# A graph, attention and feed-forward layer on one core: second layer's steps woven between the heads, eight whole steps, six loads in flight

## The chip, the cores and the metric

One core of one Trainium2 chip runs the whole kernel. The metric is device time in microseconds (us) of one execution; before the change it is 191.67 us, the median of three runs (191.62 to 193.46). The profile shows one execution of its own, which took 191.82 us.

## The reference

The input is a block of 128 nodes x 768 features and 4096 edges (src, dst) between the nodes. All is fp32.

- `xn = layernorm(x)`.
- Graph attention, layer 1: for each of 8 heads `h = xn @ W1[:, head]` (768 x 768), two dot products of each row of h with vectors a_src and a_dst give a source and a target score, the score of an edge is `leaky_relu(source + target, 0.2)`, softmax over the edges that end in a node, and the messages are summed. Then `+ b1` and elu (x where positive, exp(x) - 1 elsewhere).
- Layer 2: the 8 x 768 hidden features times W2 (6144 x 768), one head of the same attention, `+ b2`.
- Beside it linear attention: q, k, v from `xn` (12 heads of 64), features `relu(z) + 0.001`, `num / den`, and an output projection.
- `x = x + layer 2 + projection`, then `x + gelu(layernorm(x) @ w_in + b_in) @ w_out`, a feed-forward of width 48.

## The kernel before, in words

**Steps.** A step multiplies the 128 columns of a stationary tile by one 128 x 768 block of weights and adds to a PSUM bank pair `acc`. There are 120 steps in groups: heads 0 to 2 (6 steps each), q, k, v (6 each), heads 3 to 7, layer 2 (48 steps, 6 for each head's hidden block) and the output projection (6). `STEPS`, `FIRST` and `LAST` number them (lines 35 to 42). Three steps share one load of 1152 KB into one of `RAW` = 4 buffers; SyncE issues the loads in order, each once the subtractions or matmuls on the block that it overwrites are done (lines 248 to 262).

**Whole and split steps.** TensorE multiplies fp32 in two ways (`step`, line 659). A whole step uses the raw block (fp32, two passes for each half: four matmul records). A split step uses fp32r, one pass, with each operand parted into a high and a low part: three products, six records. The split costs a cast on ScalarE (`split_hi`, line 310, w_hi) and a subtraction on VectorE (`split_lo`, line 476, w_lo). `WHOLE` (line 52) lists the 22 whole steps; the other 98 are split.

**Order.** No planner runs: every engine goes through the same loop over step numbers i (lines 388, 572, 759), and tables of offsets say in which iteration each small operation stands in that engine's queue. ScalarE casts for step i + 6 and VectorE subtracts for step i + 5 at the end of iteration i. A head's chain is: take h out of PSUM (ScalarE), scores (two dot products, VectorE), row (TensorE), add_scores (ScalarE), maximum (VectorE), exponent (ScalarE), normalise (VectorE), scale_att (ScalarE, line 352), turn_att (TensorE transposes the attention tile, line 711), turned_att (ScalarE), aggregate (TensorE, line 719), add_b1 and elu_exp (ScalarE), elu (VectorE), and hidden_hi and hidden_lo (ScalarE, VectorE), which part the hidden block for layer 2. For heads 0 to 2 maximum stands 6, normalise 7 and turn_att 10 iterations after the head's last step. Head 0 ends with step 5, so its maximum stands in iteration 11, and its transposition on TensorE between steps 15 and 16.

**Edges.** `hot` holds, for 32 groups of 128 edges, one-hot rows of src and dst. GpSimd makes 16 of them (lines 297 to 303), VectorE 48 (`hot_rows`, line 456). After step 10 TensorE multiplies them to a 128 x 128 count of edges (line 692), and in iteration 11 VectorE copies it, derives `absent`, and prepares the bias rows (`counts`, line 487), all ahead of the first maximum.

**Linear attention.** Six pairs of its heads are worked off in small stages that start at the steps in `PAIR_STARTS` (line 79).

**Start.** x lands, VectorE takes mean and variance, GpSimd the power -0.5 (line 300), VectorE normalises in two halves, TensorE transposes six blocks after 13 warm-up products, ScalarE copies xT out of PSUM and step 0 may begin.

Of the kernel before, what the change touches and what calls it, by code (L numbers as in the profile page):

```python
# [5 lines left out]
ALU = mybir.AluOpType  # L6
# [30 lines left out]
STEPS = [(g, j) for g, (_, _, n) in enumerate(GROUPS) for j in range(n)]  # L37
# [14 lines left out]
WHOLE = (0, 1, 2, 3, 4, 7, 8, 9, 10, 12, 13, 15, 18, 22, 24, 28, 30, 36, 48, 58, 64, 65)  # L52
# [29 lines left out]
SRC_BY_POOL, SRC_BEFORE_RSTD = 16, 1  # L82
HOT_BEFORE_LO, HOT_BEFORE_SPLITS, HOT_REST_AT = 10, 19, 2
COUNT_AT, COUNTED_AT = 10, 11
SMALLS_AFTER, VECS_AFTER, FIRST_VECS_AFTER = 3, 4, 2
# [8 lines left out]
def build_gps_layer(nc, x, src, dst, w1, w2, qkv, proj, vectors, b1, rows, pm, w_in, b_in, w_out, out):  # L94
    ctx = ExitStack()
    with ctx:  # L96
# [13 lines left out]
        hid_hi = sb("hid_hi", [P, HEADS * TB, P], F32R)  # L110
        hid_lo = sb("hid_lo", [P, HEADS * TB, P], F32R)
# [18 lines left out]
        diag = sb("diag", [P, P])  # L130
        ident = sb("ident", [P, P])
        ones = sb("ones", [P, P])
        column = sb("column", [P, P], BF16)
# [11 lines left out]
        endf = sb("endf", [P, 2, EC])  # L145
# [7 lines left out]
        minus_half, eps, top, ntop, den, dene, rden = (columns[:, k:k + 1] for k in range(7))  # L153
# [8 lines left out]
        hot = scratch[:, 0:2 * EC * P // 2].bitcast(BF16).rearrange("p (a c n) -> p a c n", a=2, c=EC)  # L162
# [28 lines left out]
        first_landed = [sem(f"first_landed{i}") for i in range(STEPS_PER_LOAD)]  # L191
        x_landed_2 = sem("x_landed_2")
        const_ready, ident_ready, rstd_ready = sem("const_ready"), sem("ident_ready"), sem("rstd_ready")
        hot_src_ready, hot_dst_ready, endf_ready = sem("hot_src_ready"), sem("hot_dst_ready"), sem("endf_ready")
# [6 lines left out]
        diag_ready, row_psum, score_ready = sem("diag_ready"), sem("row_psum"), sem("score_ready")  # L201
# [3 lines left out]
        agg_psum, y_ready, neg_ready, elu_exp_ready = sem("agg_psum"), sem("y_ready"), sem("neg_ready"), sem("elu_exp_ready")  # L205
# [20 lines left out]

        def raw_of(s):
            u = s // STEPS_PER_LOAD
            return raw[:, u % RAW, s % STEPS_PER_LOAD, :]

        def wait_raw(eng, s):

            u = s // STEPS_PER_LOAD
            if u == 0:
                eng.wait_ge(first_landed[s], 16)
            else:
                eng.wait_ge(raw_landed[u % RAW], 16 * (u // RAW + (u % RAW > 0)))
# [5 lines left out]
        def _(sp):  # L243
# [4 lines left out]
            for u in range(LOADS):  # L248
# [9 lines left out]
                if u:  # L258
                    sp.dma_start(raw[:, u % RAW, :, :], weight_view(u)).then_inc(raw_landed[u % RAW], 16)
                else:  # L260
                    for s in range(STEPS_PER_LOAD):
                        sp.dma_start(raw[:, 0, s, :], weight_view(0)[:, s, :]).then_inc(first_landed[s], 16)
# [4 lines left out]
                for c, g in CHAINS:  # L267
                    if u == (FIRST[g] // STEPS_PER_LOAD + VECS_AFTER if c else FIRST_VECS_AFTER):
# [14 lines left out]
        def _(pool):  # L283
            nc.gpsimd.iota(column[:, :], [[1, P]], base=0, channel_multiplier=0,
                           allow_small_or_imprecise_dtypes=True).then_inc(const_ready, 1)
            nc.gpsimd.memset(minus_half[:, :], -0.5).then_inc(const_ready, 1)
            nc.gpsimd.memset(eps[:, :], FEATURE_EPS).then_inc(const_ready, 1)
            nc.gpsimd.memset(ones[:, :], 1.0).then_inc(const_ready, 1)
            nc.gpsimd.memset(row_sb[:, :], 0.0).then_inc(rows_clear, 1)
# [19 lines left out]
        def _(act):  # L309
# [532 lines left out]
```

## Time and profile before

| | |
|---|---|
| median of three runs | 191.67 us |
| profiled execution, whole / span | 191.82 / 190.1 us |
| TensorE busy (matmul) | 180.6 us, 95% |
| weight loads | 160.6 us, 84% |
| VectorE busy | 159.2 us, 84% |
| ScalarE busy | 135.2 us, 71% |
| GpSimd busy | 14.6 us, 8% |
| DMA moved | 55.75 MB, mean 293 GB/s |
| mean granted TensorE clock | 0.994 of 2.4 GHz |

The span runs from the first to the last instruction; the execution's own time is 1.7 us longer. A busy share is an average over the span: TensorE's records overlap each other, so 95% doesn't say that it does useful work for 95% of the time; the distance from one start to the next does. VectorE's and ScalarE's records overlap their neighbours a little too.

### The profile page before, as it was taken

The page shows a single profiled execution, that of the slowest core. Times are in us where ns is not written, and L with a number is a line of the kernel's source. Part 1 is how long each engine was busy: PE and PEld are TensorE (multiplying, and loading weights), DVE is VectorE, ACT ScalarE, POOL GpSimd, SP SyncE. Part 2 cuts the span into 40 slices and gives each one's busy share as a digit, 9 for nine tenths or more (in the row PEclk, how much of TensorE's full clock was granted, in tenths as well). Part 3 has the DMA queues.
Part 4 walks back from the last instruction along what each step waited for, and adds up shares of the span by engine and source line. Part 5 has one row for each costly group of instructions (what it writes and reads, how often), then busy time and mean ns, then how long its engine had stood idle before and what let it go on. Part 6 is the DMA issues. An engine that isn't in the chain of part 4 may idle for free.

```text
span 190.1 us, 3035 instructions
## 1 busy us (share of the span) xinstructions
PE 180.6 (95%) x1057; PEld 160.6 (84%) x1057; DVE 159.2 (84%) x326; ACT 135.2 (71%) x241; POOL 14.6 (8%) x29
## 2 busy tenths in 40 slices
PE   4899999999999999999999999999999999999963
PEld 5757587878889889899897898889998999999741
DVE  1499979969877999999999999999999679988422
ACT  3061536799999964989999998896985497862420
POOL 3699000000000000000000000000000000000010
PEclk9999999999999999999999999999999999999997
DMA  6999999999889999999898878996889986900002
GB/s 192 369 421 357 386 406 400 340 391 335 254 257 311 301 406 414 351 353 367 320 346 328 296 278 268 393 292 219 333 292 409 332 300 234 394 3 0 0 0 83
DMA packets 18802, 55.75 MB, mean 293 GB/s; under 512 B 1450, under 2 KB 2218, under 8 KB 18788
## 3 DMA queue, kind: packets, MB, share of 16 engines
q1 hardware_dynamic: 18356, 55.34, 80.2%
q10 hardware_dynamic: 432, 0.23, 0.4%
q8 instruction: 8, 0.13, 0.3%
q14 instruction: 6, 0.05, 0.1%
HBM read 55.17 MB, written 0.39 MB: 292 GB/s over the span
## 4 chain that ended last, share of the span: by engine, by line
issue 85%; POOL 7%; DMA 3%; PE 2%; DVE 1%; ACT 0%; ACTq 0%; POOLq 0%
POOL scratch L302 6%; DMA ends<-in_dst_dram 3%; PE acc L798 1%; PE small L793 1%; POOLq L96 0%; POOL scratch L298 0%; DVE yt L605 0%; POOL rstd L300 0%; PE wk L621 0%; DVE hf L453 0%; ACT et L430 0%; ACTq L318 0%; ACTq L317 0%; ACT f_hid L433 0%; POOL endf L295 0%
## 5 line engine op out<-in xcount | busy, mean ns | idle before, releaser
L479 DVE TENSOR_TENSOR w_lo<-raw,w_hi 128x768 fp32r<-128x768 f32 x98 | 88.9, 952 | 4.9 <-ACT w_hi L315 4.8
L315 ACT CAST w_hi<-raw 128x768 fp32r<-128x768 f32 x98 | 78.7, 842 | 15.2 <-DMA raw<-in_w_dram 11.1
L684 PE MATMUL acc<-raw,xT 128*128 128x384 f32 x88 | 30.8, 487 | 0.2 <-ACT xT L325 0.2
L684 PE MATMUL acc<-w_hi,xT_hi 128*128 128x384 f32 x88 | 26.0, 376 | 0.0
L684 PE MATMUL acc<-w_hi,hid_hi 128*128 128x384 f32 x96 | 25.7, 349 | 0.0
L684 PE MATMUL acc<-w_hi,hid_lo 128*128 128x384 f32 x96 | 24.4, 335 | 0.0
L684 PE MATMUL acc<-w_lo,hid_hi 128*128 128x384 f32 x96 | 24.4, 335 | 0.0
L684 PEld LDWEIGHTS acc<-raw,xT 128*128 128x128 f32 x88 | 16.1, 191 | 8.4 <-ACT xT L325 0.4
L684 PE MATMUL acc<-w_hi,xT_lo 128*128 128x384 f32 x88 | 22.5, 335 | 0.0
L684 PE MATMUL acc<-w_lo,xT_hi 128*128 128x384 f32 x88 | 22.4, 336 | 0.0
L513 DVE CUSTOM_DVE_ANT_0 qk<-h,vecs 128x768 f32<-128x768 f32 x18 | 17.1, 952 | 0.8 <-ACT h L336 0.8
L684 PEld LDWEIGHTS acc<-w_hi,hid_hi 128*128 128x128 f32 x96 | 16.4, 189 | 1.3 <-issue 1.0
L684 PEld LDWEIGHTS acc<-w_hi,hid_lo 128*128 128x128 f32 x96 | 17.4, 188 | 0.0
L684 PEld LDWEIGHTS acc<-w_lo,hid_hi 128*128 128x128 f32 x96 | 17.3, 188 | 0.0
L684 PEld LDWEIGHTS acc<-w_hi,xT_hi 128*128 128x128 f32 x88 | 15.1, 190 | 2.6 <-issue 0.7
L684 PEld LDWEIGHTS acc<-w_hi,xT_lo 128*128 128x128 f32 x88 | 15.9, 188 | 0.0
L684 PEld LDWEIGHTS acc<-w_lo,xT_hi 128*128 128x128 f32 x88 | 15.9, 188 | 0.0
L365 ACT ACTIVATE yt<-wk,b_sb 128x128 f32<-128x128 f32 x48 | 13.3, 377 | 0.7 <-PE wk L719 0.7
L305 POOL TENSOR_TENSOR rstd<-vpe,columns 128x1 f32<-128x1 f32 x1 | 0.6, 574 | 161.8 <-DVE vpe L449 161.8
L719 PEld LDWEIGHTS wk<-attT,h 128*128 128x128 f32 x96 | 11.9, 191 | 0.5
L719 PE MATMUL wk<-attT,h 128*128 128x128 f32 x96 | 12.0, 275 | 0.0
L302 POOL TENSOR_SCALAR scratch<-column,endf 128x128 bf16<-128x128 bf16 x15 | 11.1, 758 | 0.0
(103 smaller groups left out, 216.0 us busy)
## 6 DMA issues: line engine op xcount, KB each, us to landing
raw<-in_w_dram SPq DMA_DIRECT2D x31, 1152.0 KB, 7.2
vecs<-in_vectors_dram SPq DMA_DIRECT2D x9, 768.0 KB, 5.8
raw<-in_qkv_dram SPq DMA_DIRECT2D x6, 1152.0 KB, 7.6
raw<-in_proj_dram SPq DMA_DIRECT2D x2, 1152.0 KB, 6.0
raw<-in_w_dram SPq DMA_DIRECT2D x3, 384.0 KB, 4.6
out_dram<-yt SPq DMA_DIRECT2D x2, 192.0 KB, 1.9
x_sb<-in_x_dram ACTq DMA_DIRECT2D x1, 192.0 KB, 3.2
x_sb<-in_x_dram SPq DMA_DIRECT2D x1, 192.0 KB, 3.0
```

The source lines that it names most:

```text
L302: last = nc.gpsimd.tensor_scalar(hot[:, 0, c, :], column[:, :], endf[:, 0, c:c + 1], None, ALU.is_equal)
L305: nc.gpsimd.tensor_tensor(rstd[:, :], vpe[:, :], minus_half[:, :], ALU.pow).then_inc(rstd_ready, 1)
L315: nc.scalar.copy(w_hi[:, n % PARTS, :], raw_of(s)).then_inc(hi_done, 1)
L365: last = nc.scalar.activation(yt[:, t * P:(t + 1) * P], block(wk, t), ACT.Identity, bias=b1_sb[:, c, t:t + 1], scale=1.0)
L479: nc.vector.tensor_tensor(w_lo[:, n % PARTS, :], raw_of(s), w_hi[:, n % PARTS, :].bitcast(F32), ALU.subtract).then_inc(lo_done, 1)
L513: return nc.vector.tensor_tensor_reduce(out=qk[:, :], in0=h[:, c % 2, :], in1=vecs[:, a, :], scale=1.0, scalar=0.0, op0=ALU.mult, op1=ALU.add,
L684: last = nc.tensor.matmul(bank[:, a, 0:HALF], left, right[:, a * HALF:(a + 1) * HALF], start=opens and k == 0, stop=closes and k == len(pa ...
L719: last = nc.tensor.matmul(block(wk, t), h[:, c % 2, cols], attT[:, :], start=True, stop=True)
L793: last = nc.tensor.matmul(small[0:HID, 0:P], w_in_sb[:, t, :], et[:, t * P:(t + 1) * P], start=(t == 0), stop=(t == TB - 1))
L798: last = nc.tensor.matmul(acc[1 - G_OUT % 2][:, a, 0:HALF], f_hid[:, :], w_out_sb[:, a * HALF:(a + 1) * HALF], start=True, stop=True)
```

## The change

Weaving: after heads 0 to 2 and q, k, v the order becomes head 3, layer-2 block 0, head 4, block 1, ... head 7, block 4, then blocks 5, 6, 7 and the output. Layer 2 sums in bank pair 1 from step 42 to step 113, all heads from 3 on and the output use bank pair 0. The hidden blocks are kept in three slots instead of eight, and hidden_hi of head c waits until layer 2 has used block c - 3.

```
+RUNS = ([(g, 0) for g in LEAD_IN] + [run for k, g in enumerate(WOVEN) for run in ((g, 0), (G_L2, k))]
+        + [(G_L2, c) for c in range(len(WOVEN), HEADS)] + [(G_OUT, 0)])
+STEPS = [(g, r * TB + j) for g, r in RUNS for j in range(TB)]
+BANK = {g: k % 2 for k, g in enumerate(LEAD_IN)} | {g: 0 for g in WOVEN} | {G_L2: 1, G_OUT: 0}
+HIDDEN = 3
+VECS_AT = [2] + [LAST[g] // STEPS_PER_LOAD + 3 for g in G_HEAD[1:]] + [35]
-RAW = 4
-PARTS = 7
+RAW = 6
+PARTS = 8
-WHOLE = (0, 1, 2, 3, 4, 7, 8, 9, 10, 12, 13, 15, 18, 22, 24, 28, 30, 36, 48, 58, 64, 65)
+WHOLE = (0, 1, 2, 8, 13, 18, 24, 31)
-PAIR_STARTS = (41, 53, 65, 71, 78, 92)
+PAIR_STARTS = (38, 44, 56, 61, 69, 79)
+HOT_RUN, HOT_PAIR, SINGLE_LOADS = 8, 2, 2
+HOT_BEFORE_LO, HOT_AT = 3, (0, 1, 3, 4, 6)
+PIECES = ((0, 1), (1, 3), (3, TB))
```

First steps: loads 0 and 1 are issued as six single blocks. GpSimd makes only constants, `ident` ahead of the clearing of row_sb and of `column`, and the power. VectorE makes all 64 one-hot rows in eight runs of bf16 tensor-tensor comparisons, three before the low part of x, the others in iterations 0, 1, 3, 4 and 6; tiles lie in pairs, so the edge products read every second element. x is normalised, transposed and copied in pieces of one, two and three blocks.

```
-                nc.gpsimd.tensor_scalar(hot[:, 0, c, :], column[:, :], endf[:, 0, c:c + 1], None, ALU.is_equal)
+            def hot_run(n):
+                a, r = n // (EC // HOT_RUN), n % (EC // HOT_RUN)
+                pairs = HOT_RUN // HOT_PAIR
+                like = [P, pairs, P, HOT_PAIR]
...
+                nc.vector.tensor_tensor(hot[:, a, r * pairs:(r + 1) * pairs, :, :], column[:, :, :].unsqueeze(1).broadcast_to(like),
+                                        ends_of_run.unsqueeze(2).broadcast_to(like), ALU.is_equal).then_inc(hot_ready, 1)
-                    last = nc.tensor.matmul(small[:, 0:P], hot[:, 1, c, :], hot[:, 0, c, :],
+                    last = nc.tensor.matmul(small[:, 0:P], hot[:, 1, u, :, k], hot[:, 0, u, :, k],
```

Elu and softmax: b1 is raised by 1 once, so that y + 1 is kept; elu is min(exp(y), 1) against y + 1, by one exponential with bias -1, and hidden_hi and hidden_lo subtract the 1. The maximum comes negated out of a minimum with scale -1, the denominator's epsilon is the reduction's start value, and the row of source scores is a product of a broadcast column with the identity.

```
-                nc.scalar.activation(et[:, :], yt[:, :], ACT.Relu, scale=-1.0).then_inc(neg_ready, 1)
-                act.wait_ge(neg_ready, c + 1)
-                nc.scalar.activation(et[:, :], et[:, :], ACT.Exp, scale=-1.0).then_inc(elu_exp_ready, 1)
+                nc.scalar.activation(et[:, :], yt[:, :], ACT.Exp, bias=minus_one[:, 0:1], scale=1.0).then_inc(elu_exp_ready, 1)
-                nc.vector.tensor_scalar(diag[:, :], ident[:, :], alpha[:, 0:1], None, ALU.mult).then_inc(diag_ready, 1)
-                nc.vector.tensor_scalar(ntop[:, :], top[:, :], -1.0, None, ALU.mult).then_inc(top_ready, 1)
-                link(nc.vector.tensor_scalar(dene[:, :], den[:, :], DENOM_EPS, None, ALU.add))
+                nc.tensor.matmul(plane[:, 0:P], alpha[:, 0:1].broadcast_to([P, P]), ident[:, :],
+                                 start=True, stop=True).then_inc(row_psum, 1)
+                nc.vector.tensor_scalar(b1_sb[:, :, :], b1_sb[:, :, :], 1.0, None, ALU.add).then_inc(bias_ready, 1)
```

## Rows read from the trace of the kernel before

**Rows 1.** Timeline of TensorE: start us, us, engine, line, operation, names, shape, count.
```profile
2.40 5.36 PE L627 MATMUL small<-ones,ident 128*128 128x128 f32 x26 [2.40 <-POOL ident L292]
...
18.42 5.32 PE L684 MATMUL acc<-raw,xT 128*128 128x384 f32 x16
23.58 1.95 PE L692 MATMUL small<-scratch 128*128 128x128 bf16 x32
25.34 0.59 PE L684 MATMUL acc<-w_hi,xT_hi 128*128 128x384 f32 x2
...
30.32 1.45 PE L684 MATMUL acc<-raw,xT 128*128 128x384 f32 x4
31.77 0.33 PE L711 MATMUL plane<-ident,att 128*128 128x128 f32 x1
31.86 0.60 PE L684 MATMUL acc<-w_hi,xT_hi 128*128 128x384 f32 x2
...
155.08 0.51 PE L684 MATMUL acc<-w_hi,hid_hi 128*128 128x384 f32 x2
...
169.64 0.51 PE L656 MATMUL acc<-row_parts,pick 128*128 128x384 f32 x2
...
178.56 2.62 PE L627 MATMUL small<-ones,ident 128*128 128x128 f32 x22
```

**Rows 2.** List of waits: who waited for whom, us in total, times, longest.
```profile
DVE w_lo L479 <- ACT w_hi L315: 4.8, 8, 1.5
...
PE plane L711 <- ACT att L352: 0.6, 2, 0.3
```

**Rows 3.** Windows: us, busy PE, PEld, DVE, ACT, POOL, PEclk, DMA share, GB/s.
```profile
10.00:20.00 10.00, 10.00 (x37) 6.72 (x37) 9.82 (x45) 3.98 (x7) 9.15 (x13) 1.00 1.03 382
...
30.00:34.00 4.00, 4.00 (x24) 3.12 (x23) 3.89 (x10) 2.97 (x6) 0.00 (x0) 1.00 1.02 398
...
188.00:190.00 2.00, 0.00 (x0) 0.00 (x0) 0.00 (x0) 0.00 (x0) 0.00 (x0) 0.50 0.38 134
```

**Rows 4.** Timeline of ScalarE; in brackets its idle time before, and what ended it.
```profile
18.40 0.83 ACT L315 CAST w_hi<-raw 128x768 fp32r<-128x768 f32 x1 [4.17 <-DMA raw<-in_w_dram]
...
22.76 0.83 ACT L315 CAST w_hi<-raw 128x768 fp32r<-128x768 f32 x1 [2.07 <-DMA raw<-in_w_dram]
26.57 0.83 ACT L315 CAST w_hi<-raw 128x768 fp32r<-128x768 f32 x1 [2.98 <-DMA raw<-in_w_dram]
...
31.32 0.40 ACT L352 ACTIVATE att<-score,columns 128x128 f32<-128x128 f32 x1 [0.37 <-DVE columns L540]
```

**Rows 5.** Timeline of VectorE, first normalisation and first head's chain.
```profile
8.08 0.92 DVE L453 TENSOR_SCALAR hf<-x_sb,mv,rstd 128x384 f32<-128x384 f32 x2 [2.77 <-POOL rstd L300]
...
25.57 0.29 DVE L489 COPY count<-small 128x128 f32<-128x128 f32 x1 [0.98 <-PE small L692]
...
29.01 0.29 DVE L529 SCALAR_TENSOR_TENSOR expo<-score 128x128 f32<-128x128 f32 x1
...
29.74 0.95 DVE L479 TENSOR_TENSOR w_lo<-raw,w_hi 128x768 fp32r<-128x768 f32 x1
30.61 0.28 DVE L537 CUSTOM_DVE_ANT_0 score<-expo,count 128x128 f32<-128x128 f32 x1
...
31.20 0.94 DVE L479 TENSOR_TENSOR w_lo<-raw,w_hi 128x768 fp32r<-128x768 f32 x1
```

**Rows 6.** Groups of VectorE: count, busy us, mean ns of one, idle before.
```profile
L460 DVE TENSOR_SCALAR scratch<-column,endf 128x128 bf16<-128x128 bf16 x48 | 8.5, 268 | 0.0
...
L524 DVE TENSOR_SCALAR diag<-ident,alpha 128x128 f32<-128x128 f32 x9 | 2.6, 287 | 0.3
...
L533 DVE TENSOR_SCALAR columns<-columns 128x1 f32<-128x1 f32 x9 | 1.4, 154 | 0.3
L539 DVE TENSOR_SCALAR columns<-columns 128x1 f32<-128x1 f32 x9 | 1.4, 154 | 0.3
```

**Rows 7.** Windows of steps 36 to 65 and of steps 66 to 113.
```profile
61.66:105.89 44.23, 44.23 (x266) 39.56 (x265) 42.57 (x86) 38.01 (x75) 0.00 (x0) 1.00 0.95 351
105.89:169.64 63.75, 63.45 (x396) 61.02 (x395) 59.97 (x87) 51.66 (x82) 0.00 (x0) 1.00 0.83 296
```

More of the change, by code:

```diff
@@ L152, in build_gps_layer @@
         columns = sb("columns", [P, 8])
-        minus_half, eps, top, ntop, den, dene, rden = (columns[:, k:k + 1] for k in range(7))
+        minus_half, eps, ntop, den, rden, minus_one = (columns[:, k:k + 1] for k in range(6))
         mrec = sb("mrec", [P, 2])
@@ L322, in _ @@
             nc.scalar.activation(expo[:, 0:1], ident[:, 0:1], ACT.Exp)
-            for a in range(2):
-                act.wait_ge(xT_psum, a + 1)
-                nc.scalar.copy(xT[:, 3 * a:3 * a + 3, :].rearrange("p t n -> p (t n)"), wk[:, a, 0:HALF]).then_inc(xT_f_ready, 1)
-            nc.scalar.copy(halves(xT_hi[:, :, :].rearrange("p t n -> p (t n)")), blocks(wk)).then_inc(xT_hi_ready, 1)
+            for k, (t0, t1) in enumerate(PIECES):
+                act.wait_ge(xT_psum, k + 1)
+                piece = small[:, 0:P] if k == 0 else wk[:, k - 1, 0:(t1 - t0) * P]
+                nc.scalar.copy(xT[:, t0:t1, :].rearrange("p t n -> p (t n)"), piece).then_inc(xT_f_ready, 1)
+            act.wait_ge(xT_f_ready, len(PIECES))
+            nc.scalar.copy(xT_hi[:, :, :], xT[:, :, :]).then_inc(xT_hi_ready, 1)
             for s in range(LEAD_HI):
@@ L335, in take @@
                     act.wait_ge(agg_psum, c - 1)
[L336 removed]
+                nc.scalar.copy(halves(h[:, c % 2, :]), blocks(acc[BANK[g]])).then_inc(h_ready, 1)
             def add_scores(c):
@@ L626, in keep_warm @@
                 for _ in range(n):
-                    nc.tensor.matmul(small[:, 0:P], ident[:, :], ones[:, :], start=True, stop=True)
+                    nc.tensor.matmul(plane[:, 0:P], ident[:, :], ones[:, :], start=True, stop=True)
             pe.wait_ge(const_ready, 4)
@@ L631, in _ @@
             keep_warm(WARM_START)
-            turn_halves(xn, xn_ready, xT_psum)
+            for k, (t0, t1) in enumerate(PIECES):
+                pe.wait_ge(xn_ready, k + 1)
+                for t in range(t0, t1):
+                    to = small[:, 0:P] if k == 0 else wk[:, k - 1, (t - t0) * P:(t - t0 + 1) * P]
+                    last = nc.tensor.transpose(to, xn[:, t * P:(t + 1) * P], ident[:, :])
+                last.then_inc(xT_psum, 1)
             def stationary(s):
@@ L781, in _ @@
             for a in range(2):
-                last = nc.tensor.matmul(acc[G_OUT % 2][:, a, 0:HALF], attT[:, :],
+                last = nc.tensor.matmul(acc[BANK[G_OUT]][:, a, 0:HALF], attT[:, :],
                                         h[:, HEADS % 2, a * HALF:(a + 1) * HALF], start=False, stop=True)
@@ L797, in _ @@
             for a in range(2):
-                last = nc.tensor.matmul(acc[1 - G_OUT % 2][:, a, 0:HALF], f_hid[:, :],
+                last = nc.tensor.matmul(acc[BANK[G_L2]][:, a, 0:HALF], f_hid[:, :],
                                         w_out_sb[:, a * HALF:(a + 1) * HALF], start=True, stop=True)
```

172 lines of the change are left out of this document (85 added, 87 removed).

## The prediction

> **What bounds the kernel now.** Read first the rows of windows, then the queues one engine at a time. TensorE stands in the table at 95% of the span, but a matmul's recorded duration overlaps the next, so the test is start to start. A split step costs 1.04 us: 14 of them run from 155.08 to 169.64 without a pause. A whole step costs 1.29 us: four, 7 to 10, from 18.42 to 23.58 [rows 1]. From step 0 to the end of the output group TensorE waits twice, 0.6 us together, each time for an attention tile [rows 2]. So nearly everywhere the time is the sum of TensorE's own work, and DMA, VectorE and ScalarE keep just ahead of it.
>
> The first 34 us are narrower. DMA is at 1.03 of its engines from 10 to 20 us and at 1.02 from 30 to 34 [rows 3]; what lands is set by bytes, not by when a load was issued. ScalarE shows the landings, because its casts sit idle until them: load 3 at 18.4, load 4 at 22.7, load 5 at 26.55 us [rows 4]. And the first head's chain is only just in time: edge counts on VectorE from 25.57 to 29.01, then maximum, one subtraction, normalise, ScalarE's scaling done at 31.72, TensorE's transposition at 31.77, step 16 at 31.86 [rows 1, 4, 5].
>
> **The change, part by part.**
>
> *Eight whole steps instead of 22.* Fourteen steps take 0.25 us less of TensorE. The price is 14 casts and 14 subtractions (0.83 and 0.87 us start to start [rows 4, 5]), which lie beside TensorE while its cover of five steps holds. It doesn't hold in one place. Step 15 was whole and read its raw block itself; now it is split, and its subtraction stands in VectorE's queue in iteration 10, ahead of the counts of iteration 11. It cannot run before load 5.
>
> *First steps.* The reciprocal root now has GpSimd to itself. Before, VectorE waited 2.77 us for it and normalised at 8.08 [rows 5]; some 2.1 us of that go, so step 0 starts near 7.7 us instead of 9.8. This is given back: step 6 needs load 2, which lands at 13.4, then a cast and a subtraction, 15.2; step 9 needs load 3, 18.4 + 1.8 = 20.2. More loads in flight and single loads move nothing here, since the 16 engines are full either way. I cost both at nothing; their cover is that saturation.
>
> *Edge rows.* VectorE made 48 rows in 8.5 us, 0.18 us each start to start [rows 6]; now it makes all 64 in eight runs of 1024 columns. No row has such a run. From the subtraction's 0.87 us for 768 columns the upper end is 1.13 us; eight old rows, 1.4 us, bound it on the other side of no gain at all, and four times the 0.2 us of an old row, 0.8, is the lower end. I take 1.13, the nearest kind of operation. The Trainium skill (VectorE: DVE Perf Modes, "What auto-detection actually checks") says that a two-source operation takes its doubled mode if every tensor is 16-bit with step 1, which holds here; an estimate by that page is 0.60 us a run, and the sum below would then be 0.2 us less, 191.8.
>
> VectorE's queue with 1.13: normalisation ends 6.9, cast of the edges 7.05, three runs 10.45, the low part of x 11.3, subtractions 3 and 4 13.05, then run, 5, run, 6, 7, run, run, 9, 10, run, 11, which ends at 23.95; scores of head 0 (1.9) 25.85; 12 and 14 27.6. The cast of 15 is done at 27.4, so subtraction 15 ends at 28.5.
>
> *The chain that moves.* Counts 3.44 us [rows 5] plus 0.1 for the new addition on b1: 32.05. Maximum without its negation, 0.73 - 0.2: 32.6. Subtraction 16, 0.87: 33.45. Normalise without its addition, 0.59 - 0.18: 33.85. To the end of ScalarE's scaling 0.52 (31.20 to 31.72 [rows 4, 5]): 34.4. TensorE transposes and starts step 16 at 34.5, where it started at 31.86: **2.65 us late**. What queues behind: TensorE ends step 15 near 31.2 (29.8 with quick edge rows) and stands before the transposition for 3 to 4.5 us; ScalarE stands before the copy of the turned tile with its casts of steps 20 and on behind it; the issue queue holds the vectors of head 2 until scores of head 1, 36.6 instead of 34.2, which is early enough, since they are wanted in iteration 19.
>
> *From step 16 on* TensorE is the sum again. Less: step 22, 0.25; steps 28, 30, 36, 48, 58, 64 and 65 against the new 31, six, 1.5; the two waits, 0.6, which a later TensorE and shorter chains remove. I cost the row product (a broadcast column as weights instead of a diagonal) at nothing, still two passes of 128 columns. The edge matmuls now read every second element of 32 pairs of tiles, 1.76 us before (23.58 to 25.34); doubled at worst, it lies in the same wait.
>
> *Weaving, three hidden blocks.* Steps 36 to 113 took TensorE 108.0 us, 44.2 + 63.75, and VectorE 102.5 busy [rows 7]. The same work remains. VectorE gains five subtractions, 4.4, and loses about 0.55 per head in diagonal, negation and addition [rows 6], 2.9: 104.0 against TensorE's 106.4, 98%. So TensorE still sets it. Hidden block 7 is finished in iteration 108 for step 108, but VectorE gets there when step 105 or 106 is done: nothing, 0.9 if it is late. The single exponential frees 7 us of ScalarE, which was not the bound. The tail's order is unchanged: nothing.
>
> **Sum** against the profiled execution (191.82 us, span 190.1, which is 0.15 above the median of the runs): + 2.65 - 0.25 - 1.5 - 0.6 = + 0.3, less 0.1 for smaller waits: **192.0 us**. Its own range is 190.5 (quick edge rows and load 5 two us earlier, step 16 at 33.1) to 192.7.
>
> **The rivals.**
>
> *The clock falls in the wait (slower).* At 188 to 190 us, after the last matmul at 186.8, the granted clock is 0.50, 1.2 GHz [rows 3]; in the whole stretch of steps no wait is over 0.4 us. Here TensorE stands for 3 to 4.5 us before step 16. The warm-ups took 0.206 us a record from 2.40 on and 0.119 at 178.56 [rows 1], nearly half speed, for about 4.7 us. If step 16 starts at half speed and needs 3.4 to 4.7 us to recover, half of it is lost, 1.7 to 2.3: **194.0 us**. It decides from the point where the wait is longer than the clock is held. The Trainium skill (TensorE: Matmul & The Clock Gate, "HAM oscillation — how this bites in real kernels") has the same mechanism, a matmul loop whose waits throttle the next burst; by it this rival would be the rule. Against it: TensorE is solidly busy from 20 to about 30 us, and quick work elsewhere may shorten the wait.
>
> *The early part is bound by landings alone (faster).* If the counts are not held up, step 15 starts at 26.55 + 1.8 = 28.4 instead of 30.32, 1.9 gained; from there nine old whole steps against one, 8 x 0.25 = 2.0, and the waits 0.6: **187.3 us**. It needs the counts done by 27, so load 5 three us earlier than now; rows 3 speak against it, the small packets before load 4 might speak for some of it.
>
> *VectorE becomes the bound of the woven stretch (slower).* At 98% it has 2% to lose to waits. Over the whole kernel its subtractions waited 4.8 us for casts [rows 2]. If it idles 4 to 5% there, as it did before (102.5 of 108), 104.0 becomes 109, 2.6 more than TensorE: **194.6 us**.
>
> **How the numbers follow.** Forecast 0.36; clock 0.27; landings alone 0.24; VectorE 0.08; the rest 0.05 spread on both sides. A measurement of this kernel tells 1% from no change, so within is 189.8 to 193.6. Faster: 0.24. Within: the forecast, a sixth of the clock case and half of the rest: 0.45. Slower: most of the clock case and VectorE's: 0.31. The range leaves out the faster half of the landings case and the last of the slow ones: 188.4 to 194.6; the forecast's own is 190.5 to 192.7.
>
> **What would show it.** Right: an idle of TensorE over 2.5 us before the transposition of the first attention tile, released by ScalarE; counts starting within 0.3 us after the subtraction of step 15; casts idle until about 26.5; step 0 before 8 us. Wrong: that idle under 1 us, or load 5 landed before 24. The clock rival: a granted clock under 1.00 between 30 and 40 us. VectorE's: TensorE idle on subtractions after 60 us. Edge rows: a mean near 0.6 or 1.1 us.

## The result, and the profile after

The changed kernel takes 203.21 us, median of four executions (201.53 to 205.73), against 191.84 us (191.62 to 193.46) for the kernel before on the same chip. The ratio of comparable runs is **1.048 [1.042, 1.055]**: about 5% slower, where I forecast no change (192.0, range 188.4 to 194.6). The profiled execution took 205.73 us, span 203.6, and holds three stretches at half the TensorE clock; the ratio compares executions at full clock, 201.5 us.

Windows of the changed kernel: three short ones, then steps 36 to 113, the stretch of [rows 7]. Columns as in [rows 3].

```profile
35.50:38.80 3.30, 3.30 (x17) 3.30 (x16) 3.30 (x5) 2.41 (x6) 0.00 (x0) 0.50 0.68 221
148.20:151.40 3.20, 3.20 (x13) 3.20 (x12) 1.35 (x2) 2.28 (x8) 0.00 (x0) 0.50 0.04 9
175.50:178.80 3.30, 2.92 (x9) 2.92 (x10) 2.93 (x4) 1.03 (x2) 0.00 (x0) 0.50 0.02 5
65.27:183.92 118.65, 111.04 (x672) 105.25 (x672) 104.06 (x161) 89.32 (x156) 0.00 (x0) 0.97 0.75 273
```

PEclk 0.50 is 1.2 GHz. The last row is the case in one line: the stretch took 118.65 us, where it took 108 before, while VectorE was busy for 104.06 of them, 88%. It is neither fully busy nor ahead of TensorE.

TensorE's timeline shows the waits, in brackets with who ended them:

```profile
7.45 1.46 PE L709 MATMUL acc<-raw,xT 128*128 128x384 f32 x4
...
31.01 0.51 PE L709 MATMUL acc<-w_hi,xT_lo 128*128 128x384 f32 x2
34.16 0.33 PE L737 MATMUL plane<-ident,att 128*128 128x128 f32 x1 [2.63 <-ACT att L365]
34.24 0.60 PE L709 MATMUL acc<-w_hi,xT_hi 128*128 128x384 f32 x2
...
142.18 0.87 PE L632 MATMUL wk<-ident,scratch 128*128 128x128 f32 x6 [1.80 <-DVE scratch L585]
...
147.10 1.99 PE L745 MATMUL wk<-attT,h 128*128 128x128 f32 x12 [1.81 <-DVE ao_lo L607]
...
172.42 0.51 PE L709 MATMUL acc<-w_hi,hid_lo 128*128 128x384 f32 x2
175.88 1.01 PE L709 MATMUL acc<-w_hi,hid_hi 128*128 128x384 f32 x2 [2.95 <-DVE hid_lo L571]
176.69 0.84 PE L709 MATMUL acc<-w_lo,hid_hi 128*128 128x384 f32 x2
```

The first row is step 0, 2.3 us earlier than before; 34.24 is step 16, which stood at 31.86 [rows 1]; 142.18 is the turn of the attention output after step 85; 147.10 the aggregate of a head after step 87; 175.88 is step 108, the first that reads hidden block 7. Its records take 1.01 and 0.84 us instead of 0.6 and 0.51: half clock.

Where the time went, by the start of a step in the two profiled executions:

| step | before | after | difference |
|---|---|---|---|
| 0 | 9.78 | 7.45 | -2.3 |
| 15 | 30.32 | 30.32 | 0.0 |
| 16 | 31.86 | 34.24 | +2.4 |
| 36 | 61.66 | 65.27 | +3.6 |
| 114 | 169.99 | 183.92 | +13.9 |
| end of span | 190.1 | 203.6 | +13.5 |

Of the 13.5 us the half clock has some 4.2 (205.73 against 201.5 for executions without it). Of the rest about 2 lie before step 36 and 7 between steps 36 and 114.

### The profile page after: what moved, and what is told of

Read it like the earlier page. It is cut to its first block, busy times and chain, and to the rows that moved or that the text cites. A ratio compares the mean times of both kernels' runs of the same rounds, so it can differ in the third digit from the quotient of the medians.

```text
span 203.6 us, 3043 instructions
## 1 busy us (share of the span) xinstructions
PE 183.3 (90%) x1085; PEld 168.3 (83%) x1085; DVE 163.9 (81%) x276; ACT 140.6 (69%) x248; POOL 4.0 (2%) x13
## 4 chain that ended last, share of the span: by engine, by line
issue 93%; PE 2%; DMA 1%; DVE 1%; ACT 0%; POOLq 0%; POOL 0%
DMA x_sb<-in_x_dram 1%; PE acc L824 1%; PE small L819 1%; POOLq L112 0%; DVE stats L482 0%; POOL rstd L316 0%; DVE yt L624 0%; PE wk L640 0%; DVE hf L469 0%; ACT et L446 0%; DVE stats L484 0%; ACT f_hid L449 0%; DVE mv L464 0%; DVE vpe L465 0%
## 5 line engine op out<-in xcount | busy, mean ns | idle before, releaser
L498 DVE TENSOR_TENSOR w_lo<-raw,w_hi 128x768 fp32r<-128x768 f32 x112 | 102.4, 951 | 14.8 <-ACT w_hi L326 14.5
L326 ACT CAST w_hi<-raw 128x768 fp32r<-128x768 f32 x112 | 89.0, 849 | 11.1 <-DMA raw<-in_w_dram 7.7
L709 PE MATMUL acc<-w_hi,xT_hi 128*128 128x384 f32 x116 | 34.3, 377 | 2.9 <-DVE w_lo L498 2.9
L709 PE MATMUL acc<-w_lo,xT_hi 128*128 128x384 f32 x116 | 30.1, 341 | 0.0
L709 PE MATMUL acc<-w_hi,xT_lo 128*128 128x384 f32 x116 | 29.9, 339 | 0.0
L709 PEld LDWEIGHTS acc<-w_lo,xT_hi 128*128 128x128 f32 x116 | 21.7, 194 | 0.0
L709 PE MATMUL acc<-raw,xT 128*128 128x384 f32 x32 | 11.3, 486 | 0.0
L349 ACT COPY h<-acc 128x768 f32<-128x768 f32 x9 | 7.2, 801 | 2.2 <-PE acc L709 2.2
L646 PE MATMUL plane<-ones,ident 128*128 128x128 f32 x48 | 7.3, 320 | 1.6 <-POOL ident L309 1.6
L646 PEld LDWEIGHTS plane<-ones,ident 128*128 128x128 f32 x48 | 7.1, 235 | 1.8 <-POOL ones L306 1.6
## 6 DMA issues: line engine op xcount, KB each, us to landing
out_dram<-yt SPq DMA_DIRECT2D x2, 192.0 KB, 1.9
x_sb<-in_x_dram SPq DMA_DIRECT2D x1, 192.0 KB, 3.0
x_sb<-in_x_dram ACTq DMA_DIRECT2D x1, 192.0 KB, 3.2
```

The lines of the kernel that those rows point to most:

```text
L326: nc.scalar.copy(w_hi[:, n % PARTS, :], raw_of(s)).then_inc(hi_done, 1)
L349: nc.scalar.copy(halves(h[:, c % 2, :]), blocks(acc[BANK[g]])).then_inc(h_ready, 1)
L498: nc.vector.tensor_tensor(w_lo[:, n % PARTS, :], raw_of(s), w_hi[:, n % PARTS, :].bitcast(F32), ALU.subtract).then_inc(lo_done, 1)
L646: nc.tensor.matmul(plane[:, 0:P], ident[:, :], ones[:, :], start=True, stop=True)
L709: last = nc.tensor.matmul(bank[:, a, 0:HALF], left, right[:, a * HALF:(a + 1) * HALF], start=opens and k == 0, stop=closes and k == len(pa ...
```

## The experiments

Each is given against the kernel before on its own chip. "Wait" is TensorE's. Waits with two decimals are the brackets of the timeline; small ones with one decimal are counted from start to start, 0.16 us more, since a record of 0.51 us overlaps the next by that much. A median can hold executions with stretches at half clock, so the mean granted clock of the executions (1.00 is full) is given where it bears on the reading.

### The three waits of the trace, one by one

**The attention output turned later.** The trace of the changed kernel, VectorE and then ScalarE, around step 85:

```profile
141.84 0.29 DVE L585 TENSOR_TENSOR scratch<-small,mrec 128x128 f32<-128x128 f32 x1
142.04 0.95 DVE L498 TENSOR_TENSOR w_lo<-raw,w_hi 128x768 fp32r<-128x768 f32 x1
146.00 0.96 DVE L607 TENSOR_TENSOR ao_lo<-wk,ao_hi 128x768 fp32r<-128x768 f32 x1 [3.00 <-ACT ao_hi L437]
146.87 2.69 DVE L498 TENSOR_TENSOR w_lo<-raw,w_hi 128x768 fp32r<-128x768 f32 x3
```

```profile
144.26 0.27 ACT L371 COPY attT<-plane 128x128 f32<-128x128 f32 x1 [3.11 <-PE plane L737]
144.43 0.84 ACT L326 CAST w_hi<-raw 128x768 fp32r<-128x768 f32 x1
145.16 0.80 ACT L437 CAST ao_hi<-wk 128x768 fp32r<-128x768 f32 x1
145.85 0.84 ACT L326 CAST w_hi<-raw 128x768 fp32r<-128x768 f32 x1
```

This is a ring through three in-order queues. TensorE waits for the divide (141.84), so its transposition of a head's tile is late; ScalarE stands 3.11 us for that tile with ao_hi behind it; VectorE stands 3.00 us for ao_hi; TensorE's next aggregate waits for ao_lo, because both use wk.

```
-PAIR_STARTS = (38, 44, 56, 61, 69, 79)
+PAIR_STARTS = (38, 44, 56, 61, 69, 94)
```

> The sixth attention pair starts at step 94 instead of 79, so the turn of its output moves from step 85 (amid head 6's chain) to step 100. Order theory: the two idles of TensorE around it (1.8 + 1.8 us) go, and the half-speed stretch after them (1.4 us in a run that has it): 197 to 198 us against 201.5. Throughput theory (VectorE at 98% in the woven stretch is the bound, whatever the order): the wait turns up elsewhere, over 200.5 us.

Measured: 201.04 us, 1.038 [1.030, 1.045], every execution with some half clock (0.975 to 0.989). Both waits at 85 and 87 are gone, but 3.6 us stand before step 108. Steps 36 to 113 take 114.03 us, all at full clock; in the changed kernel they take 118.65, or about 115.6 without the 3 us of its half clock. So 3.6 us of waits taken away gave 1.6.

Its clock fell elsewhere: early, after a wait of 1.81 us before step 9, and not around the 3.60 us. Windows of both places, and the first record of step 108:

```profile
22.20:25.50 3.30, 3.30 (x18) 2.99 (x18) 3.27 (x7) 2.45 (x4) 0.00 (x0) 0.50 1.03 402
166.00:174.00 8.00, 4.40 (x26) 4.08 (x25) 8.00 (x10) 5.72 (x8) 0.00 (x0) 1.00 0.01 2
```

```profile
170.68 0.62 PE L709 MATMUL acc<-w_hi,hid_hi 128*128 128x384 f32 x2 [3.60 <-DVE hid_lo L571]
```

**Hidden chain earlier.** `elu_exp`, `elu`, `hidden_hi`, `hidden_lo` of the later heads:

```
-BESIDE_AT = dict(zip(STAGES, (1, 2, 5, 4, 5, 6, 6, 7, 9, 8, 10, 10, 13, 14, 16, 19)))
+BESIDE_AT = dict(zip(STAGES, (1, 2, 5, 4, 5, 6, 6, 7, 9, 8, 10, 10, 12, 13, 14, 16)))
```

> For heads 3 to 7 exp, elu and the two parts of the hidden block stand 1, 1, 2 and 3 iterations earlier, so block 7 is finished in iteration 105 instead of 108, the step that uses it. Order theory: the idle before step 108 shrinks from 3.0 us to 0.4 (three subtractions of 0.87 us fewer ahead of it), 198.5 to 199 us against 201.5, and the half-speed stretch after it goes where a run has it. Throughput theory: over 200.5 us.

Measured: 202.73 us, 1.048 [1.041, 1.055]. In its trace the wait at step 108 fell from 2.95 to 0.59 us, and no time was gained (steps 36 to 113 take 116.3 us at full clock, against the same 115.6): new waits stand at 72 (0.7, on pair features) and 98 (1.1, on an attention tile).

**Whole steps back around the first chain.**

```
-WHOLE = (0, 1, 2, 8, 13, 18, 24, 31)
+WHOLE = (0, 1, 2, 8, 12, 13, 14, 15, 18, 24, 31)
```

> Steps 12, 14 and 15 are whole again. If their subtractions held up the counts, the counts start at 25.6 us instead of 28.2, step 16 at about 32.1 instead of 34.2 with no idle before the transposition, and the granted clock stays at 1.00 between 30 and 40 us: 199 to 199.5 us against 201.5, 1.5 more off in runs that had the half-speed stretch. If the start is bound by landings, step 16 stays at 34.

Measured: 203.63 us, 1.046 [1.035, 1.057]. Step 16 starts at 31.86, as before the change, and there is no half clock before step 36. The late waits are those of the changed kernel, with half clock at 139 to 143 and 173 to 177 us, and the gain doesn't show in the median, because three of its four executions have half clock and the changed kernel's 201.5 has none. Like with like, it is 1 us or more: 200.63 at 0.998 against 201.5, and 203.5 to 203.8 against 204.87 at 0.981 to 0.983.

**All three.** 

> The three edits together. Order theory: their gains add, 2.1 + 3.6 + 2.7 us: 193 us, without any stretch at half clock. Throughput theory: VectorE is still the bound, 197 or more.

Measured: 199.63 us, 1.033 [1.027, 1.039], full clock throughout the profiled execution. Step 36 is back at 61.74. But steps 36 to 113 still take 114.9 us against 108.3, and against the 115.6 of the changed kernel without its half clock: some 7 us of waits, nine of 0.3 to 1.5 us, behind subtractions, features, attention tiles, the turn and the hidden part. So the three named waits are not the cause of the late part; they are where it showed.

**Slack given back there.** The same with five more whole steps, 51, 62, 65, 76 and 87. 

> e4's three edits plus five whole steps among the woven heads (51, 62, 65, 76, 87). e4 left 7.4 us of waits of TensorE in steps 36 to 113 while VectorE idled 11.5 us there, mostly on casts. Cast-queue theory (ScalarE's casts stand in order behind stages that wait for TensorE, and VectorE has too little slack to make it up): five subtractions and casts fewer give 4.4 us of slack, TensorE pays 1.3; the waits fall from 7.4 to 3 or 4: 2 to 3 us faster than e4, about 1.02 times the kernel before. If only the places of single stages matter: within 1 us of e4, 1.03.

Measured: 198.21 us, 1.032 [1.028, 1.037]. Nothing gained: the waits stand at the same operations and are 1.4 us shorter in all, which TensorE pays back with 5 x 0.25 us. Five whole steps take 5 casts and 5 subtractions away, 4.4 us of VectorE, so a plain shortage over the stretch is not the whole of it.

### The old order with the rest of the change

The order, banks, vector loads, eight hidden blocks, four load and seven part buffers and pair starts as before; everything else of the change kept.

```
-RUNS = ([(g, 0) for g in LEAD_IN] + [run for k, g in enumerate(WOVEN) for run in ((g, 0), (G_L2, k))] ...
+RUNS = [(g, 0) for g in LEAD_IN + WOVEN] + [(G_L2, c) for c in range(HEADS)] + [(G_OUT, 0)]
-HIDDEN = 3
+HIDDEN = 8
-PAIR_STARTS = (38, 44, 56, 61, 69, 79)
+PAIR_STARTS = (41, 53, 65, 71, 78, 92)
```

**With the eight whole steps.** 

> The changed kernel with the old order of groups (heads, then layer 2), eight hidden blocks, four buffers of loads, the old pair starts, but all its other edits, its eight whole steps too. If weaving costs the time: the three late waits of the woven part are gone, what stays is step 16 at 34.2 and the heads' stretch of steps 36 to 65 with VectorE over its limit (five more subtractions than before in 44 us at 96%): 193 to 195 us, 1.01 to 1.02 times the kernel before. If the missing whole steps cost it: 1.04 or more.

Measured: 195.41 us, 1.016 [1.011, 1.021], every execution with some half clock (0.985 to 0.989). Steps 36 to 113 take 108.07 us with some 1 us of waits.

**With the old 22.** 

> As e6, with the 22 whole steps of the kernel before: what is left of the change is the first steps, the quick edge rows, elu and softmax. Step 0 at 7.6 us; by the sum of TensorE's work 1.5 to 2 us faster than before if landings let the first steps use the start (four whole steps at once are not bound by casts), otherwise the same within 0.5 us.

Measured: 190.35 us, **0.989 [0.985, 0.994]**, better than both kernels. Its waits of TensorE, list of waits (total, times, longest):

```profile
PE plane L645 <- POOL ident L308: 1.6, 1, 1.6
PE wk L639 <- DVE hf L468: 1.0, 1, 1.0
PE plane L736 <- ACT att L364: 0.5, 2, 0.3
...
```

Of all its waits only this last lies among the steps. In its timeline step 16 starts at 30.08:

```profile
28.32 1.45 PE L708 MATMUL acc<-raw,xT 128*128 128x384 f32 x4
30.00 0.33 PE L736 MATMUL plane<-ident,att 128*128 128x128 f32 x1 [0.22 <-ACT att L364]
30.08 0.60 PE L708 MATMUL acc<-w_hi,xT_hi 128*128 128x384 f32 x2
```

So with the old whole steps the early start is not given back: 1.8 of its 2.1 us arrive at step 16 (31.86 before). And the eight whole steps cost 5 us in the old order (1.016 against 0.989): 4.4 stand at step 16 (34.50 against 30.08), and the half clock behind that wait has 1.6 (the two profiled executions lie 6.0 apart).

### The clock

> The changed kernel with 32 unused 128-column products put into four of TensorE's waits (after steps 15, 85 and 87, before step 108), into columns of a bank that nobody reads. They fill 2.4, 1.4, 1.4 and 2.4 us of waits of 2.8, 2.0, 2.0 and 2.9. Clock theory: the granted clock is 1.00 from 10 us to the end in every run, and runs that lost about 1.4 us for each stretch at half speed gain it back, 201.5 at most; the runs in the comparison that had none stay the same (1.05 times before). If the fall does not come from idling, stretches at 0.5 remain.

The kernel is the changed one with 32 products (128 columns, result unused) put into four of its waits:

```
...
+                if i == 108:
+                    hold_clock(10, 1)
                 step(i)
+                if i in (15, 85, 87):
+                    hold_clock(10 if i == 15 else 6, 0)
```

Its windows, where the changed kernel has the three half-clock stretches:

```profile
30.00:40.00 10.00, 9.60 (x65) 8.87 (x64) 9.72 (x23) 7.48 (x17) 0.00 (x0) 1.00 0.77 310
140.00:150.00 10.00, 9.06 (x65) 8.68 (x64) 5.49 (x8) 4.89 (x13) 0.00 (x0) 1.00 0.66 242
170.00:180.00 10.00, 9.27 (x61) 9.08 (x60) 9.74 (x12) 7.12 (x10) 0.00 (x0) 1.00 0.18 66
```

Measured: 202.79 us (202.15 to 203.21), 1.055 [1.050, 1.059], every execution at 0.995 or more. So it is the idling that drops the clock; as two of four executions of the changed kernel kept it unaided, the surer case is the one before step 108 further down. Filling the waits gives 205 down to 203 and nothing against the executions of the changed kernel that kept their clock anyway, 201.5: the 4.8% are not the clock's.

### Weaving by itself

**The woven order alone**, on the unwoven kernel with the old whole steps: 58 became 52, since a step of layer 2 cannot be whole, and the last pair starts at 94. 

> The unwoven kernel with the old whole steps (0.989 of before) with the woven order put in and nothing else but the whole step 58 moved to 52 and the last pair from 92 to 94. Theory A (the woven order itself costs waits, because chains of heads, pairs and hidden blocks now stand in one stretch of the in-order queues): 193 to 195 us, 1.01 of before, 3 to 5 us of TensorE's waits between steps 36 and 114. Theory B (the cost lies in the other pair starts and in the missing whole steps): 190.4 us, as unwoven, under 1.5 us of waits there.

Measured: 197.37 us, 1.026 [1.020, 1.032], 7 us over 190.35, every execution with some half clock (0.983 to 0.988). Its TensorE timeline shows nearly all of it at one place:

```profile
162.78 0.51 PE L709 MATMUL acc<-w_hi,hid_lo 128*128 128x384 f32 x2
166.89 1.01 PE L709 MATMUL acc<-w_hi,hid_hi 128*128 128x384 f32 x2 [3.60 <-DVE hid_lo L571]
167.70 0.84 PE L709 MATMUL acc<-w_lo,hid_hi 128*128 128x384 f32 x2
```

After steps 97 and 100 it has two waits of 0.5 us, before 108 this one of 3.6, and steps 108 to 110 take 5.74 us instead of 3.12 at half clock: 1.0 + 3.6 + 2.6 = 7.2. VectorE has no gap at the end of it:

```profile
160.67 0.95 DVE L565 SCALAR_TENSOR_TENSOR hf<-et,yt 128x768 f32<-128x768 f32 x1
161.54 4.43 DVE L498 TENSOR_TENSOR w_lo<-raw,w_hi 128x768 fp32r<-128x768 f32 x5
165.89 0.95 DVE L571 SCALAR_TENSOR_TENSOR hid_lo<-hf,hid_hi 128x768 fp32r<-128x768 f32 x1
```

The five subtractions from 161.54 are those for steps 108 to 112. The one for 108 is done at 162.4, before TensorE ends step 107 at 163.1, so by its own subtraction step 108 would not wait. But `hid_lo` of block 7 stands in iteration 108, behind the subtraction for 112: four more at 0.87 and hid_lo itself, 0.95, end at 166.84, and TensorE goes on at 166.89. At every other step VectorE may fall back by four subtractions, 3.5 us, unseen; at this one it needs its whole lead of five. It had lost that lead earlier, 1.76 us of it while it stood for ao_hi before 157.20.

**With the changed pair starts**, 38 to 79. 

> The same with the changed kernel's pair starts (38 to 79). Theory A: 1.5 to 3 us above the run before it, by waits on the attention output near step 85. Theory B: 194 to 196 us, nearly all of the woven order's price.

Measured: 201.78 us, 1.047 [1.039, 1.054]: 4 us more, above the 1.5 to 3 of theory A, and the woven order alone is not what theory B says. Its trace has the ring at 85 and 87 (1.8 us each), half clock behind it, and the wait before 108, 2.96 us. The one execution that kept its clock (0.999) took 200.18.

**With the eight whole steps**, pair starts (41, ..., 94), buffers as before the change. 

> The woven order with the eight whole steps and the last pair at 94, but eight hidden blocks, four load buffers and seven part buffers as before the change. If the buffers cost nothing: the time of the changed kernel with its last pair moved, 1.037 of before, near 199. If three hidden blocks or six loads cost something: 197 or less. Against the old whole steps it should stand 5 us higher, as in the old order, if the two causes add up.

Measured: 199.94 us, 1.039 [1.033, 1.045], the same as with three hidden blocks, six loads and eight part buffers (1.038, the first experiment, whose earlier pairs also stood at their new places). By this, and more plainly by the like run below, the buffers cost and give nothing. The whole steps cost 2.5 us here, with some half clock on both sides (0.982 to 0.988), and 5 in the old order, where 1.6 of the 5 is half clock on one side alone.

**Fewer whole steps in the old order.** Only those up to 24 kept. 

> The old order with the other small edits, whole steps kept up to 24 (14 of them) and the eight from 22 and 28 to 65 split. If VectorE and ScalarE have room there: eight times 0.25 us less than the 190.35 us of all 22, near 188.4, 0.98 of before. If splitting them uses up the lead of the casts: the same 190 or more, with waits of TensorE on w_lo between steps 24 and 70.

Measured: 191.87 us, 0.998 [0.996, 1.001], 1.7 us slower than with all 22, though eight steps each take TensorE 0.25 us less. Before the attention tiles after steps 21 and 27 TensorE loses 1.4 and 0.8 us, where the other has 0.4 and none. **Kept up to 30:** 

> The old order with whole steps as before up to 30 (17 of them) and 36, 48, 58, 64 and 65 split. If the early ones (22, 28, 30) give the lead and the late ones cost only TensorE's 0.25 us each: 189.1 us, 0.983 of before. If TensorE waits for the added casts: 190.4 or more.

Measured: 190.71 us, 0.991 [0.987, 0.995], no different from 22. The 1.25 us of the five late ones did not arrive.

### The late block, the clock behind it, and the queue

**The woven order alone with the hidden chain earlier** (12, 13, 14, 16). 

> The woven order with old whole steps and pair starts, and the hidden block's chain at 12, 13, 14 and 16 instead of 13, 14, 16 and 19. Theory A (one late block before step 108 is the price: 3.6 us of wait and 2.6 us of half clock in the profile of the run without this edit): 6 us less, 191.3, 1.00 of before, the wait under 0.8 us and no half clock. Theory B (the order is short of room everywhere, and a wait taken away comes back elsewhere, as in the changed kernel): 195 or more, with waits of TensorE between steps 96 and 108 in its place.

Measured: 195.92 us, 1.016 [1.008, 1.024], full clock. That is 2 us less than without the edit, and the half clock that went was worth 2.6: the waits taken away by themselves gave nothing, as theory B has it. The wait before 108 went from 3.60 to 1.36 us and the half clock with it; new ones came: 0.9 us after step 62, and 1.4 instead of 0.5 after step 97. VectorE's timeline shows one of the new stands:

```profile
156.19 0.95 DVE L498 TENSOR_TENSOR w_lo<-raw,w_hi 128x768 fp32r<-128x768 f32 x1
160.06 0.96 DVE L607 TENSOR_TENSOR ao_lo<-wk,ao_hi 128x768 fp32r<-128x768 f32 x1 [2.91 <-ACT ao_hi L437]
```

VectorE stood 2.91 us to make an operand that TensorE wants only in step 114, while its subtractions waited behind. ScalarE now has the exponential of head 7 ahead of ao_hi in the same iteration.

**With the change's buffers.** 

> The same with three hidden blocks, six loads and eight part buffers, as the change has them. If the buffers cost nothing: within 0.5 us of the run before it; if they give lead to the casts, 0.5 to 1 us less.

Measured: 196.26 us, 1.018 [1.010, 1.026]. Nothing.

**Products in the wait before step 108**, chain left late. 

> The woven order with the late chain left as it was, and 28 products of 128 columns whose result is not used between steps 107 and 108, about 3.1 us of work in the wait of 3.6. If the half clock behind the wait is caused by idling: full clock from 150 us to the tail, steps 108 to 110 in 3.1 us instead of 5.7, and 194.7, 1.013 of before. If it is not: the same half clock and 197.4.

Measured: 197.94 us, 1.028 [1.018, 1.037], every execution at 0.996 or more, where without the products all four had 0.983 to 0.988. Windows of the products, and of steps 108 to 110:

```profile
163.20:169.30 6.10, 6.10 (x56) 6.10 (x55) 5.39 (x7) 2.34 (x4) 0.00 (x0) 1.00 0.53 204
169.30:172.50 3.20, 3.20 (x21) 3.20 (x20) 0.91 (x1) 1.58 (x2) 0.00 (x0) 1.00 0.00 0
```

Full clock, and the three steps in 3.2 us instead of 5.7, as expected. But 28 products were 56 records and 6.2 us, not the 3.1 I had counted: fp32 takes two passes for these too. They overran the wait by 2.6 us, just what the clock gave back, so the total stayed. The cause is shown; the gain is not, since the products were twice too long.

**ao_lo later**, in iteration 108, on top of the earlier hidden chain.

```
-AO_TURN, AO_HI, AO_LO = (PAIR_STARTS[-1] + k for k in (6, 7, 6))
+AO_TURN, AO_HI, AO_LO = (PAIR_STARTS[-1] + k for k in (6, 7, 14))
```

> The woven order with the hidden chain moved, and ao_lo of the linear attention in VectorE's iteration 108 instead of 100. Coupling (VectorE stands 2.9 us for ao_hi of ScalarE while its subtractions wait behind): the 1.5 us wait before step 108 goes, 194.4 us. Short of time: under 0.5 us gained, 195.6, since ao_lo's own 0.95 us stands in the queue all the same.

Measured: 194.59 us, 1.012 [1.006, 1.018]: 1.3 us less in the medians, 0.7 by the ratios, on different chips and with intervals that overlap, so the gain in time is not clear of the noise. In the traces the shift is plain: step 108 starts at 165.45 instead of 167.23, though 0.5 us of it go to a new wait after step 115. VectorE:

```profile
156.48 0.95 DVE L498 TENSOR_TENSOR w_lo<-raw,w_hi 128x768 fp32r<-128x768 f32 x1
158.09 1.83 DVE L498 TENSOR_TENSOR w_lo<-raw,w_hi 128x768 fp32r<-128x768 f32 x2 [0.66 <-ACT w_hi L326]
...
164.24 0.95 DVE L571 SCALAR_TENSOR_TENSOR hid_lo<-hf,hid_hi 128x768 fp32r<-128x768 f32 x1
165.11 2.69 DVE L498 TENSOR_TENSOR w_lo<-raw,w_hi 128x768 fp32r<-128x768 f32 x3
167.72 0.95 DVE L607 TENSOR_TENSOR ao_lo<-wk,ao_hi 128x768 fp32r<-128x768 f32 x1
```

The stand of 2.91 us is gone, in its place are waits for casts, 0.66 us the longest; hid_lo starts at 164.24 instead of 166.22, and step 108 waits for nothing. The same operations in the same time, one of them later in its queue.

**VectorE's time taken away.** The subtractions of steps 90 to 113 on 384 columns, the rest of w_lo keeping older values; hidden chain earlier, ao_lo in its old place.

```
+                cols = HALF if 90 <= s < 114 else D
```

> The woven order with the hidden chain moved, and the subtractions of steps 90 to 113 on 384 of 768 columns (the rest of w_lo keeps older values): some 0.4 us less of VectorE in each, 10 us in all. Short of time: the waits at the linear attention's products (1.4), at the turn (0.5) and before step 108 (1.5) go, 193 us. Coupling: those that hang on ScalarE's order stay, at least 2 of the 3.4 us, 195 us.

Measured: 193.57 us, 1.006 [1.003, 1.009], 2.4 us less. The wait for pair features at 97 is gone, the turn's (0.5) stays, and 108 keeps 0.9. So both theories hold a part: VectorE is short of time there, and what is left hangs on the order. Halving its subtractions buys less than taking the weave out, 0.989.

## Why the prediction was wrong

**Which step failed.** "So TensorE still sets it", in the part on weaving. I added up the engines over steps 36 to 113 and compared sums, 104.0 against 106.4. VectorE's sum was right: 104.06 measured. The conclusion was not, because the sum says nothing about whether an operation's turn in its queue comes before it is wanted. In the old order `hidden_lo` of block 7 stands in iteration 84 (65 + 19), 26 us before step 108 starts at 163.40; in the woven order it stands in iteration 108 itself (89 + 19). VectorE in the kernel before:

```profile
137.44 0.95 DVE L552 TENSOR_TENSOR hid_lo<-hf,hid_hi 128x768 fp32r<-128x768 f32 x1
```

The woven order alone costs 7 us (1.026 against 0.989), 2.6 of them by the half clock that its wait brings, and the new pair starts another 4 (1.047).

| kernel | ratio to before | us over the first row | granted clock |
|---|---|---|---|
| small edits and first steps alone | 0.989 | | 0.994 to 0.998 |
| with the eight whole steps | 1.016 | 5 | 0.985 to 0.989 |
| with the woven order | 1.026 | 7 | 0.983 to 0.988 |
| with the woven order and its pair starts | 1.047 | 11 | three at 0.979 to 0.981, one at 0.999 |
| the whole change | 1.048 | 11 | 0.998 and 1.000 |

The last row counts full clock alone. Do the prices add? 5 and 11 would be 16, and the whole change with its half clock stands 14 to 16 over the first row (204.87 and 205.73); without it the sum would be 3.4 and 10, some 13, against 11. So they add nearly, or fall short by some 2 us, which runs on different chips can't tell well from noise.

**Hidden block 7: mis-sized.** The prediction put it at "nothing, 0.9 if it is late", since VectorE gets there when step 105 or 106 is done. It is 2.95 us in the changed kernel. The place of the last pair sets it, not the buffers: 2.95 and 2.96 with the pair at 79, 3.58 to 3.60 with it at 94, whether there are seven part buffers or eight. In the changed kernel VectorE came to it at 174.88, 2.1 us after TensorE had ended step 107:

```profile
169.67 0.95 DVE L565 SCALAR_TENSOR_TENSOR hf<-et,yt 128x768 f32<-128x768 f32 x1
170.53 4.42 DVE L498 TENSOR_TENSOR w_lo<-raw,w_hi 128x768 fp32r<-128x768 f32 x5
174.88 0.95 DVE L571 SCALAR_TENSOR_TENSOR hid_lo<-hf,hid_hi 128x768 fp32r<-128x768 f32 x1
```

I took VectorE to be at its full lead of five steps there. It was two ahead, which is enough everywhere but at an operation that stands behind the fifth.

**The turn of the attention output: left out.** The prediction gives the moved pairs no price and doesn't follow the last one from 92 to 79. Its turn comes after step 85, amid a head's chain: 1.8 + 1.8 us and a half clock, and 4 us in the experiment on the pair starts, which moved the other five pairs too.

**The chain that moves: right.** Forecast 2.65 us, measured 2.38 (31.86 to 34.24). Its signs are in the traces of VectorE and of ScalarE:

```profile
25.62 2.69 DVE L498 TENSOR_TENSOR w_lo<-raw,w_hi 128x768 fp32r<-128x768 f32 x3
28.23 0.28 DVE L507 COPY count<-small 128x128 f32<-128x128 f32 x1
...
31.76 0.29 DVE L548 SCALAR_TENSOR_TENSOR expo<-score 128x128 f32<-128x128 f32 x1
```

```profile
19.67 2.30 ACT L326 CAST w_hi<-raw 128x768 fp32r<-128x768 f32 x3 [3.86 <-DMA raw<-in_w_dram]
...
23.44 0.83 ACT L326 CAST w_hi<-raw 128x768 fp32r<-128x768 f32 x1 [0.78 <-DMA raw<-in_w_dram]
...
26.38 1.57 ACT L326 CAST w_hi<-raw 128x768 fp32r<-128x768 f32 x2 [0.63 <-DMA raw<-in_w_dram]
```

The counts follow the last subtraction at once (28.23, forecast 28.5), the maximum starts at 31.76 (forecast 32.05), and the cast for load 5 starts at 26.38 as against 26.57 [rows 4]: with six loads in flight it came 0.2 us earlier. TensorE's wait was 2.63 us by the record and 2.8 start to start, a little short of the 3 to 4.5 I gave. With steps 12, 14 and 15 whole again step 16 returned to 31.86.

**"Given back": right for the change, wrong as a rule.** With the first chain late, 2.3 us gained at step 0 are 0.0 at step 15. I put that down to landings alone. The unwoven kernel with whole steps has step 15 at 28.32 and keeps 1.8 us at step 16: its counts start at 24.06 instead of 28.23, and a whole step needs only the raw block. What gave the time back was the splitting of steps that sit right on a landing, not the landings alone. The rival "landings alone" put step 15 at 28.4, the place it has with the old whole steps, but by an earlier load 5, which came in no run; of its 4.4 us the unwoven kernel shows 2.1.

**Fourteen splits at 0.25 us gain: wrong in sign.** TensorE's own time falls by it. But splitting cost 5 us in the old order (4.4 by step 16 and 1.6 by the half clock behind it, in profiled executions that lie 6.0 apart), and five of the late splits, 1.25 of the 1.5 us that I counted, gained nothing when made alone (0.991 against 0.989). A whole step gives the other engines 1.29 us in which nothing is asked of them.

**Edge rows.** The eight runs:

```profile
7.57 1.90 DVE L478 TENSOR_TENSOR scratch<-column,endf 128x1024 bf16<-128x1024 bf16 x3
```

Three in 1.90 us with a record of 0.69, so 0.60 start to start. I took 1.13 from the subtraction's rate; the measurement decides for the other price. By the rule of the Trainium skill (VectorE: DVE Perf Modes, "What auto-detection actually checks"), which gave an estimate of 0.60, the trace agrees. It moved little, as the cast of step 15 ends at 27.2 in any case and VectorE began its subtraction at 27.4.

**The clock rival: its mechanism right, but it isn't the result.** Half clock followed the wait before step 16 and cost 1.6 us by step 36, just under the 1.7 to 2.3 forecast (the 3.4 us to recover in its sum had no row behind it; here the clock stood at 0.50 from 35.5 to 38.8); filling the wait with products removed it. The Trainium skill (TensorE: Matmul & The Clock Gate, "HAM oscillation — how this bites in real kernels") describes such a loop; the trace agrees in kind, three times. Two things miss: the rival wanted a wait longer than some length, and in the runs length doesn't decide (the clock fell after single waits of 1.8 us, and stayed through one of 3.60), and it didn't look at the waits behind step 36, which bring two of the three stretches. And two of four executions kept their clock and were 5% slower all the same; the rest of its 194.0 was my forecast, which failed elsewhere.

**The VectorE rival (0.08) came nearest** in time, 194.6, and in its sign in part: after 60 us TensorE is idle on what VectorE makes, though not on subtractions: on the divided output (1.80), ao_lo (1.81), hid_lo (2.95) and pair features (0.65 and 0.31). Its price came from the idle share before, 4 to 5%; the share became 12%. It deserved far more than 0.08. (The chance of "within" was added up a little wrong: its own shares give 0.43, not 0.45.)

## What to carry to other kernels

Before a re-ordering of in-order queues, don't compare totals: take each operation that crosses engines, count what stands ahead of it in its queue, and compare that with when it is wanted; one that stands behind the preparation of a step four later needs the engine's whole lead. What is wanted late should stand late: one moved subtraction let step 108 start 1.8 us earlier. Compare executions of like clock, or a wait that went and a half clock that went with it are counted as one. And measure the parts of a bundled change apart: here one part gained 1.1% and two others hid it.

## What the runs showed of the hardware

- In most traces a wait of TensorE of 2.6 to 3.6 us was followed by 3.4 to 6.8 us at half the granted clock, 1.4 to 2.6 us lost each time. Single waits of 1.8 us brought it too: with the woven order and its pair starts the clock fell at 138.3, just behind the 1.81 us after step 85. I had expected it possible at 3 to 4.5 us.
- It isn't certain: the same kernel kept its clock in two of four executions (0.998 and 1.000). With the last pair at 94 it stood at 1.00 through a wait of 3.60 us and had fallen after one of 1.81 before step 9; the changed kernel has that wait too, 1.78 us, and no fall.
- Unused products in the waits held the clock at 0.995 or more in all eight executions of two kernels. An fp32 product of 128 columns is two records and 0.22 us, so 28 of them took 6.2 us.

What stays open: at full clock the best woven version tried is 1.012 (1.006 with half of VectorE's late subtractions), and I have named only part of the remaining 4 us. A woven order with pair stages and head stages placed anew was not tried.
